# Pool's clearing of padded buffers and its first power move ahead of its last addition; PE's first turn moves ahead of the mean product

### Which function is being tuned?

```python
h = tok(x)                                           # 16x16 patches @ conv_w + position, D = 192
h = h + linear_attention(_layernorm(h))              # 12 heads of 64, 4 groups:
#     q = ln(gelu(x @ Wq[g] @ Wt[g] + bt)); kf = phi(k); out = (phi(q) @ (kf.T @ v)) / norm
#     fused = gelu(ln(out @ Wf + bf)); return fused @ Wo + bo     # ln over 768 columns
h = h + ffn0(_layernorm(h))                          # attention (12 heads of 16), then 8 experts, top 2
h = h + causal_attention(h)                          # 12 heads of 16, 25 tokens per image
h = h + ffn1(_layernorm(h))                          # attention, then 8 experts, top 2
#     _layernorm: (x - mean) / sqrt(var + 1e-5)
```

### Which lines change?

On Pool, the eight clearings and the power of job 0 are issued in the last group just before that group's last addition (m = 5), and no longer behind it; the waits of each instruction stay as they were. On PE, the first two letters of the merge string are swapped: the transposes of job 0 (F, `turn`) come ahead of the last group's mean product (T, `mean`).

```diff
         MERGE = dict(
-            pe=("TFFFTFSSFFSSFSSSSSFSSTTSFFSSSFSSFSSSTTFFFFFF...
+            pe=("FTFFTFSSFFSSFSSSSSFSSTTSFFSSSFSSFSSSTTFFFFFF...
...
+            def spread_pool(v):
+                double = ATT[JOBS[v][0]]["double"]
+                r = 2 if double else 1
+                pool.wait_ge(f_stat, 3 * v + 3)
+                pool.tensor_tensor(arstd[:, 0:r, :], ave[:, 0:r, :], half[:, 0:1].unsqueeze(2).to_broadcast([128, r, GT]), ALU.pow)\
+                    .then_inc(f_rs, 1)
+
+            def late_fills():
+                pool.wait_ge(wf_used, (GROUPS - 1) * PIECES + len(EARLY) + 1)
+                pool.memset(pr[:, :, :, :], 0.0).then_inc(late_fill, 1)
+                pool.memset(pT[:, :, :], 0.0).then_inc(late_fill, 1)
+                pool.memset(qT[:, :, :], 0.0).then_inc(late_fill, 1)
+                for a in range(2):
+                    pool.memset(vt[a][:, :, D:D + 1], 1.0).then_inc(late_fill, 1)
+                    pool.memset(vt[a][:, :, D + 1:D + HD], 0.0).then_inc(late_fill, 1)
+                pool.memset(sel[:, HT, :], 0.0).then_inc(late_fill, 1)
...
                 for m in range(1, WM):
+                    if not front and m == WM - 1:
+                        late_fills()
+                        spread_pool(0)
                     pool.wait_ge(wf_free, i * WM + m + 1 + 2)
...
-            pool.wait_ge(wf_used, (GROUPS - 1) * PIECES + len(EARLY) + 1)
-            pool.memset(pr[:, :, :, :], 0.0).then_inc(late_fill, 1)
-            ...
-            pool.memset(sel[:, HT, :], 0.0).then_inc(late_fill, 1)
-            each_step("pool", dict(spread=spread_pool, norm=norm_pool, m_stats=m_stats_pool,
+            def spread_step(v):
+                if v:
+                    spread_pool(v)
+
+            each_step("pool", dict(spread=spread_step, norm=norm_pool, m_stats=m_stats_pool,
                            load=load_pool, up=up_pool, gather=gather_pool))
```

More of the change, by code:

```diff
@@ L544, in build @@
         MERGE = dict(
-            pe=("TFFFTFSSFFSSFSSSSSFSSTTSFFSSSFSSFSSSTTFFFFFFBFBBFBFBBFBBBBSBBSFBBBFBSFSSFSSBBBSBSBBSBSBBSBBBBBBBFBBFBSBSBBSBSF"
+            pe=("FTFFTFSSFFSSFSSSSSFSSTTSFFSSSFSSFSSSTTFFFFFFBFBBFBFBBFBBBBSBBSFBBBFBSFSSFSSBBBSBSBBSBSBBSBBBBBBBFBBFBSBSBBSBSF"
                   "SBFSSBBSBBBBBBBBBBFBBFBBBBBBBFBFBBBBBFBBBBBBBBBBBBFBBBBBBBBBBBBBBBBFBFBBFBBFBBBBSBBBSFBFBBFSFSSBBSBSBSSBSSBBBS"
@@ L763, in _ @@
             lin_passes(pool, lin_pool)
[L765 to L770, removed]
             def norm_pool(v):
```

### What did one profiled run look like?

One profiled execution on the slowest core, in us unless ns is written; L12 is line 12 of the kernel. 1 busy time (PEld: TensorE's weight loads), 2 busy tenths in 40 slices (PEclk: granted clock), 3 DMA queues, 4 the chain that ended last, 5 costly groups with the idle time before them and its releaser, 6 DMA issues.

```text
span 1829.3 us, 39800 instructions
## 1 busy us (share of the span) xinstructions
PE 1597.0 (87%) x14772; PEld 1133.6 (62%) x14772; DVE 1100.5 (60%) x2097; ACT 987.9 (54%) x2103; POOL 468.2 (26%) x510
## 2 busy tenths in 40 slices
PE   6989999989998899988999674999799938999893
PEld 6636754467543576535765354788677836878872
DVE  4457755567546685465854685674378866887101
ACT  3468645676447683576843331565356614565541
POOL 0101110021000111101111302445735243543864
PEclk9999999999999899998999786999899968999997
DMA  7510074100750004610036305011300450001222
GB/s 232 161 39 2 20 228 131 40 2 2 211 155 27 27 2 145 206 40 27 2 113 183 97 10 143 23 37 39 87 21 21 132 146 26 23 24 40 77 59 62
DMA packets 78954, 139.97 MB, mean 77 GB/s; under 512 B 10824, under 2 KB 46096, under 8 KB 78512
## 3 DMA queue, kind: packets, MB, share of 16 engines
q1 hardware_dynamic: 70896, 120.56, 22.4%
q0 software_dynamic: 6912, 14.16, 3.2%
q10 hardware_dynamic: 960, 2.69, 0.5%
HBM read 105.82 MB, written 31.56 MB: 75 GB/s over the span
## 4 chain that ended last, share of the span: by engine, by line
PE 72%; DVE 13%; issue 5%; ACT 4%; POOL 3%; DMA 3%; SPq 0%; POOLq 0%; DVEq 0%; ACTq 0%
PE bank L1633 8%; PE psum_s L1633 8%; PE bank L1929 8%; PE psum_s L1941 5%; PE bank L1647 4%; PE psum_s L1689 3%; PE psum_s L1657 3%; PE psum_o L1749 3%; PE psum_o L1708 3%; PE bank L1723 2%; PE psum_s L1723 2%; DVE pT L1354 2%; PE psum_s L1780 2%; PE psum_o L1838 2%; PE psum_o L1780 2%
## 5 line engine op out<-in xcount | busy, mean ns | idle before, releaser
L1929 PE MATMUL bank<-xb,experts 96*128 96x128 f16 (+1 forms) x2880 | 220.7, 226 | 1.5 <-ACT arrival L1073 1.2
L803 POOL TENSOR_TENSOR arrival<-arrival 128x384 f16<-128x384 f32 x160 | 152.9, 965 | 247.2 <-ACT arrival L1073 246.4
L1929 PEld LDWEIGHTS bank<-xb,experts 96*128 (+3 forms) x2880 | 188.3, 100 | 28.0 <-issue 9.1
L1146 DVE SCALAR_TENSOR_TENSOR wf_low<-wf_new,wf_high 128x768 f16<-128x768 f32 x96 | 96.2, 1005 | 126.7 <-ACT wf_high L870 126.2
L870 ACT ACTIVATE wf_high<-wf_new 128x768 f16<-128x768 f32 x96 | 80.9, 842 | 169.2 <-PE psum_s L1633 77.0
L1633 PE MATMUL bank<-feat,wf_high 128*128 128x400 f16 x576 | 144.6, 333 | 0.0
L1941 PE MATMUL psum_s<-experts,arrival 128*128 (+1 forms) x1440 | 139.7, 252 | 5.6 <-POOL arrival L803 4.2
L1633 PE MATMUL psum_s<-feat,wf_high 128*128 128x400 f16 x576 | 144.5, 332 | 0.0
L752 POOL TENSOR_TENSOR scor<-scor,rec 128x200 f32<-128x200 f32 x96 | 58.5, 609 | 329.3 <-DVE rec L1220 329.3
L1220 DVE RECIPROCAL rec<-denb 128x200 f32<-128x200 f32 x96 | 133.8, 1393 | 11.2 <-ACT denb L920 11.2
L1941 PEld LDWEIGHTS psum_s<-experts,arrival 128*128 128x128 f16 x1440 | 115.8, 100 | 23.0 <-issue 11.4
(11 more groups left out here) (277 smaller groups left out, 3765.7 us busy)
## 6 DMA issues: line engine op xcount, KB each, us to landing
wf_new<-wf SPq DMA_DIRECT2D x96, 384.0 KB, 3.6
stage<-w SPq DMA_DIRECT2D x64, 288.0 KB
split_w<-stage SPq DMA_DIRECT2D x64, 288.0 KB
experts<-split_w SPq DMA_DIRECT2D x32, 576.0 KB
sorted_y<-arrival SPq DMA_DIRECT2D x80, 96.0 KB, 1.6
patch_t<-patches SPq DMA_DIRECT2D x16, 384.0 KB, 3.9
token_x<-rows_or_spots SPq DMA_DIRECT2D x8, 384.0 KB, 2.8
feat<-wqT ACTq DMA_DIRECT2D x2, 1152.0 KB, 15.2
```

Of the source, the lines that this page charges most:

```text
L803: pool.tensor_tensor(he[B % 2][1][:, 3 * j:3 * j + 3, :], geluf[j].rearrange("p (m n) -> p m n", n=128), he[B % 2][0][:, 3 * j:3 * j + 3, ...
L1146: dve.scalar_tensor_tensor(wf16[1][:, q % SLOTS, :, :], wf_new[:, q % SLOTS, :, :], W_SCALE, wf16[0][:, q % SLOTS, :, :], ALU.mult, ALU.su ...
L1929: last = pe.matmul(PB[j][:, 128 * m:128 * m + 128], experts[0:FC + k, weight_cols(B, at, 128)], xb[B % 2][0:FC + k, KC * x + k, :], start= ...
```

### How long did it take before?

| | before |
|---|---|
| three runs, us | 1836.15 (1830.99 to 1842.41) |
| profiled execution: own time, us | 1831.13 |
| profiled execution: span, us | 1829.3 |
| granted TensorE clock, share of full | 0.931 |
| PE busy | 1597.0 us, 87% |
| DVE busy | 1100.5 us, 60% |
| ACT busy | 987.9 us, 54% |
| POOL busy | 468.2 us, 26% |

### What happened to the run time?

Change in run time: -0.59%.

The changed kernel took 1824.47 us (median of nine runs, 1819.97 to 1833.52) against 1836.15 us before. The ratio is 0.9941, with a 95% interval of 0.9919 to 0.9963: 10.8 us faster, between 6.8 and 14.9 us (the ratio is taken over all executions, so it isn't exactly that of the two medians). In a second series on one chip, twelve runs against 35 of the kernel before, the ratio was 0.9950 (0.9928 to 0.9972), 9.2 us.

A forecast was written before the change was run, and what follows sets the result against it. It took a serial Pool chain (last addition, clearings, power, then DVE's normalization) to hold the kernel. Surviving 8 to 9 us, plus 1 to 2 us from the clock, less 1 us, gave 1836 - 9 = 1827; likeliest 1826, range 1816 to 1836 us.

The forecast's parts named there:

- The clearings take 3.8 us of the chain: Between Pool's last addition (ends 1006.80 us) and job 0's power (starts 1010.61 us), Pool's clearings take 3.8 us.
- The moved work fits into Pool's idle time, with some 1.9 us to spare: In Pool's 9.40 us idle before its last addition, clearings and power end about 1003.8 us, without delaying the addition.
- The transposes start 8.5 us earlier: Job 0's transposes on PE start at once after DVE's normalization, instead of at 1013.68 us: 8.5 us earlier.
- They hold PE for about 2 us and push the mean product back by a few tenths: Job 0's transposes, now first on PE, take about 2 us, so the mean product slips a few tenths of a us.
- The centring and the squaring of the last group's tail fall between job 0's steps about where they fell before: The tail's centring and squaring still fit between job 0's own steps, so most of the gain was expected to survive.
- Eight to nine microseconds survive to the end of job 0's front: At the end of job 0's front, 8 to 9 us of the gain remain, all on the path setting the end.
- The clock gives 1 to 2 us back: With PE's gap at job 0's start mostly gone, the granted clock, fallen to 0.50 there, may return 1 to 2 us.
- The danger was a lower clock in the last 699 us: Strongest opposing case: a denser start lowers the last 699 us from 0.92 to 0.90, losing 13 us; about 1840 us.
- The sum of 9 us: Whole kernel: the forecast's net gain, 1836 - 9 = 1827 us.
- 1 us lost downstream: After job 0's front, an allowance of about 1 us was kept for losses.

### Why was the prediction right?

The main cause of the measured gain is that Pool's clearings and the power of job 0 left the serial chain between the last weight product and job 0's transposes. The transposes start 0.23 us after that product instead of 8.61 us, 8.4 us earlier, and the kernel is 10.8 us faster (6.8 to 14.9; 9.2 us in a second series). Moving Pool's instructions alone gave 9.7 us. Adding 21.9 us to the same chain by more clearings cost 23.5 us (19 to 28), so its length goes into the time about one for one. Of the 9.2 us in the second series an estimated 2 us are a higher granted clock that the shorter wait doesn't explain.

- **The clearings take 3.8 us of the chain.** Right: with them alone moved the transposes came 3.8 us earlier and the kernel was 4.6 us faster (0.7 to 8.4).
- **The moved work fits into Pool's idle time, with some 1.9 us to spare.** Right: Pool sat idle for 1.86 us before its last addition and waited for ACT's eviction, as before.
- **The transposes start 8.5 us earlier.** Right, with 8.4 us.
- **They hold PE for about 2 us and push the mean product back by a few tenths.** The size was off: at the full clock they follow each other every 0.11 us and take 1.0 us in all, and the mean product, which waits for Pool's addition anyhow, wasn't pushed back at all (1.79 against 1.88 us behind the last weight product). The swap itself was worth nothing measurable: with Pool's part alone the transposes came 2.4 us later than with both, and the time was the same (9.7 us gained against 9.2 us in the same series).
- **The centring and the squaring of the last group's tail fall between job 0's steps about where they fell before.** This failed. Before, ACT squared from 1017.06 us on, while PE made job 0's q product at the half clock; in the changed kernel the q product is through at 1014.00 us, 5.8 us behind the last weight product, and its eviction then waits 1.7 us for ACT, which is still squaring. From the timeline after:

```profile
1012.48 1.52 PE L1789 MATMUL psum_o<-xTa,qkv_w 96*96 96x400 f32 x4
...
1013.63 2.20 ACT L886 ACTIVATE uneg<-upos 128x2400 f32<-128x2400 f32 x1 [2.63 <-DVE upos L1174]
...
1015.74 0.49 ACT L1013 ACTIVATE qT<-psum_s 96x400 f32<-96x400 f32 x1
```

  This also takes back most of what the swap brings. Without the swap the q product ends 0.5 us after the squaring, and its eviction starts 0.1 us later.
- **Eight to nine microseconds survive to the end of job 0's front.** Too high by the trace. The q product, now at the full clock, stretches the lead to 11.5 us, and the wait for the squaring brings it down again, so that job 0's v product starts 9.9 us earlier. But its sixteen matmuls then run at the half clock. From the chain of waits, before and then after:

```profile
1023.47 1.57 PE psum_s L1797 x8
1025.03 1.31 PE psum_o L1797 x8
```

```profile
1016.68 2.93 PE psum_s L1806 x8
1019.61 2.56 PE psum_o L1806 x8
```

  That leaves a lead of 7.3 us at the eviction of v, and when job 1's projections had run at the half clock too (5.65 us from 1040.05 us, against 4.00 us before) the lead was 5.3 us.
- **The clock gives 1 to 2 us back.** Locally this step failed. The transposes and the q product did get the full clock, but a stretch at 0.50 came all the same. Before it ran from 1008.2 to 1021.8 us, over the rest of the gap, the transposes and most of the q product; now it ran from 1016.3 to 1023.2 us, over the v product. It began 2.3 us into the 2.7 us in which PE waited for the eviction of q. PE worked about 6.5 us under it both times: the stretch lost its idle time and kept its work. The Trainium skill, "TensorE: Matmul & The Clock Gate", Part 1, says that "the default state is throttled, and activity releases the throttle"; the trace of before agrees so far as the clock fell in PE's gap, 3.1 us after the last weight product; that of the changed kernel shows too that closing a gap can leave as much work at the half clock as before.
- **The danger was a lower clock in the last 699 us.** It didn't come about: 0.92 before and after. Over the whole kernel the mean clock rose, from 0.9297 (75 executions) to 0.9323 (21 executions). Most of that rise is arithmetic: 8.4 us less at 0.50 raise the mean by 0.0020.

The sum of 9 us came out, 10.8 measured, from a start that was right, the 8.4 us at the transposes, and from three terms that the traces don't bear out or can't separate: 8 to 9 us surviving, 1 to 2 us given back by the clock, 1 us lost downstream. That these add up to the measured time is in part luck.

What the traces can't tell is where the lead is regained. On DVE's rows, counted from the last weight product, it only shrinks: 5.3 us at 50 us, 2.4 us at 281 us, some 1.5 us at 540 us. From the last weight product to the end the profiled executions took 824.2 us before (both of two) and 823.5 and 822.9 us after, a lead of only about 1 us, though the timed executions differ by 9 to 11 us. The span goes with the granted clock: a fit through all 174 executions of all these kernels, each with its own level, gives 1.4 us less for 0.001 more clock, with 2.5 us of scatter left. The profiled executions of the changed kernel had clocks of 0.929 and 0.931, below their kernel's mean of 0.9323, and those of before 0.931 twice, above theirs of 0.9297; by the fit that hides some 5 us of the lead. The rest was within the scatter of single executions, and was only argued. Open too is the swap on PE alone: PE waited as long as before, the trace was 5 us longer, and yet it was timed 6 us faster (2 to 10), at a clock 0.0037 above that of before in the same series. By the same fit that is worth 5 us; where the clock comes from isn't shown. A few microseconds of any of these differences can therefore be the clock and not the path; the 21.9 us added to the chain were long enough to be read through that.

### What carries over to other kernels?

Where one engine does housekeeping between its last contribution to one stage and the first operation that the next stage needs, look for an earlier wait of that same engine that is long enough, and move the housekeeping and the needed operation there; check that the input of the moved operation is ready before the engine's next appointment, here with 1.9 us to spare. Check the engines behind it too: the work that comes forward can meet there what it used to miss, here ACT's squaring, which held job 0's q eviction back by 1.7 us. Price such a move by the distance between two events on both sides of it, not by the spans of two profiles, and if the difference is small against the scatter, put the mean clock of each kernel beside its time and add a multiple of the same cost and see whether the time follows. Once the chain is short, don't expect a further reordering on the engine that waited to bring more.

### What did the runs show of the hardware?

Two profiled executions of the same kernel agreed far better than its timed ones. The two traces of the kernel before, from different series, and likewise the two of the changed kernel, stayed within 0.1 us of each other on DVE for 230 us behind the last weight product, while the timed executions of the kernel before ranged from 1826.45 to 1846.33 us with mean clocks from 0.924 to 0.935. So a second trace doesn't show how the timed executions differ. The Trainium skill, "TensorE: Matmul & The Clock Gate", Part 1, calls the number of slow matmuls at the start of a kernel "run-variable". The range of mean clocks here agrees that the clock's pattern differs between executions; where it does can't be shown, since only profiled executions have a trace.

Pool's large clearings cost the same wherever they stood: 1.38 us for 128x1536 in float32 by their rows, and 1.32 us from one start to the next, ahead of the addition and behind it alike. The one of 96x1024 took 0.95 us with a DVE operation of 0.76 us beside it (after) and with DVE idle (before).
